# Second cross attention of a fused two-layer block: units taken in halves of 224 query columns

**Profiler page.** The page is one execution under the profiler, slowest core; times in us unless marked ns, Lnnn a source line. Parts: engine busy times, 40 slices in busy tenths (PEclk is TensorE's granted clock), DMA queues, the critical chain, the costliest instruction groups (busy, mean ns, idle before and its releaser), DMA issues.

```text
span 198.0 us, 4174 instructions; the slowest of 8 cores (197.5 to 198.0 us)
## 1 busy us (share of the span) xinstructions
PE 187.2 (95%) x1655; PEld 142.8 (72%) x1655; DVE 108.6 (55%) x241; ACT 113.1 (57%) x278; POOL 54.8 (28%) x58
## 2 busy tenths in 40 slices
PE   8999999989999999999988999989999998989995
PEld 8956667746666645655477999877778786769994
DVE  5269777997576664202062442288988883132421
ACT  2145798247776465764434656423776868843662
POOL 5640655740399980000021300160000010104000
PEclk9999999999999999999999999999999999999999
DMA  6999970000000999949950000599100000000000
GB/s 127 292 253 288 360 157 4 2 0 0 3 2 0 233 195 218 201 87 298 318 236 3 2 0 3 177 311 314 50 0 3 0 3 5 0 3 0 3 0 12
DMA packets 3874, 20.61 MB, mean 104 GB/s; under 512 B 577, under 2 KB 1061, under 8 KB 2831
## 3 DMA queue, kind: packets, MB, share of 16 engines
q1 hardware_dynamic: 3855, 20.35, 37.9%
HBM read 15.68 MB, written 0.06 MB: 79 GB/s over the span
## 4 chain that ended last, share of the span: by engine, by line
PE 75%; DVE 14%; ACT 4%; issue 3%; POOL 3%; DVEq 0%; ACTq 0%; POOLq 0%
PE ps L1050 10%; PE ps L698 8%; PE ps L1338 7%; PE ps L1329 7%; PE ps L116 7%; PE ps L1043 6%; PE ps L1044 5%; PE ps L1252 5%; PE ps L1238 4%; DVE xa_MX L830 2%; DVE xa_MP L841 2%; PE ps L514 2%; PE ps L664 1%; PE ps L241 1%; POOL bg_stat L598 1%
## 5 line engine op out<-in xcount | busy, mean ns | idle before, releaser
L806 ACT ACTIVATE arena<-ps 125x448 f32<-125x448 f32 x96 | 47.8, 543 | 20.9 <-PE ps L1044 13.2
L841 DVE TENSOR_REDUCE xa_MP<-ps 112x1 f32<-112x500 f32 (+1 forms) x66 | 41.2, 673 | 16.3 <-PE ps L698 15.8
L1365 ACT ACTIVATE arena<-ps,consts 128x112 f32<-128x112 f32 x64 | 17.2, 358 | 11.9 <-PE ps L1338 11.9
L184 POOL TENSOR_TENSOR ln_rstd<-ln_var,minus_half 112x1 f32<-112x1 f32 x9 | 5.1, 568 | 59.5 <-DVE ln_var L168 59.5
L116 PE MATMUL ps<-minus_half 128*128 128x128 f32 x132 | 20.4, 306 | 0.9 <-POOL euler L1597 0.9
L1050 PE MATMUL ps<-arena,ytw 125*64 125x448 f32 x96 | 20.7, 552 | 0.0
L116 PEld LDWEIGHTS ps<-minus_half 128*128 128x128 f32 x132 | 19.0, 221 | 1.7 <-POOL euler L1597 0.9
L1043 PE MATMUL ps<-Q,YH 128*125 128x448 f32 x48 | 19.0, 396 | 0.0
L1238 PEld LDWEIGHTS ps<-Q,KS 128*125 128x125 f32 x96 | 15.6, 186 | 4.7 <-issue 1.8
L1238 PE MATMUL ps<-Q,KS 128*125 128x224 f32 x96 | 18.3, 284 | 0.7 <-ACT arena L806 0.4
L1044 PE MATMUL ps<-QM,YLM 128*125 128x448 f32 x48 | 17.5, 366 | 0.0
(11 more groups left out here) (176 smaller groups left out, 291.8 us busy)
## 6 DMA issues: line engine op xcount, KB each, us to landing
W<-in_w SPq DMA_DIRECT2D x4, 2048.0 KB
KS<-W SPq DMA_DIRECT2D x12, 375.0 KB, 6.9
arena<-in_a SPq DMA_DIRECT2D x2, 512.0 KB, 10.6
arena<-in_a SPq DMA_DIRECT2D x1, 1024.0 KB, 8.0
arena<-in_a SPq DMA_DIRECT2D x3, 256.0 KB, 8.8
V<-in_fold SPq DMA_DIRECT2D x1, 768.0 KB, 14.1
arena<-in_ctxT SPq DMA_DIRECT2D x1, 750.0 KB, 10.6
arena<-in_ctx SPq DMA_DIRECT2D x1, 672.0 KB
```

Source lines behind the costliest of these rows:

```text
L806: nc.scalar.activation(K.PT[:, st % 2, i, :], K.ps[0:TT, self.SCORE_BANKS[n % len(self.SCORE_BANKS)], 0:UC], ACT.Exp, scale=self.scale).th ...
L841: nc.vector.tensor_reduce(K.xa_MP[rows, i:i + 1], K.ps[rows, self.MAX_BANKS[n % len(self.MAX_BANKS)], 0:KC], axis=AX.X, op=ALU.max).then_i ...
```

**Timings so far.**

| | before |
|---|---|
| median of 3 runs | 200.03 us |
| profiled execution: its time | 199.79 us |
| its span, slowest core | 198.0 us (197.5 to 198.0 over the cores) |
| TensorE matmul busy, of the span | 187.2 us, 95% |
| ScalarE, VectorE, GpSimd | 57%, 55%, 28% |
| granted clock of TensorE | 1.0 in all slices |
| exponentials of both layers, L806 | 96, 47.8 us |
| values of the second layer, L1252 | 384, 11.9 us |
| maxima, L841 | 66, 41.2 us |

**Computes.**

```python
def _L1_xattn_ref(q, k, v, Wq, bq, Wk, bk, Wv, bv, Wo, bo):      # the layer that changes; 16 heads of 8
    qh = (q @ Wq + bq).reshape(B, LQ, HEADS, D_K).transpose(0, 2, 1, 3)
    kh = (k @ Wk + bk).reshape(B, LKV, HEADS, D_K).transpose(0, 2, 1, 3)
    vh = (v @ Wv + bv).reshape(B, LKV, HEADS, D_K).transpose(0, 2, 1, 3)
    attn = jax.nn.softmax(jnp.einsum('bhqd,bhkd->bhqk', qh, kh) * scale, axis=-1)
    concat = jnp.einsum('bhqk,bhkd->bhqd', attn, vh).transpose(0, 2, 1, 3).reshape(B, LQ, D_MODEL)
    return concat @ Wo + bo
# x is (16, 56, 128), ctx_512 is (16, 1500, 64)
x = x + _L0_xattn_ref(_layernorm(x), ctx_512, ...)   # self attention, FFN, cross attention, FFN
x = x + _L0_ffn_ref(_layernorm(x), ...)              # 8 experts, top 2
x = x + _L1_xattn_ref(_layernorm(x), ctx_512, ctx_512, ...)
x = x + _L1_ffn_ref(_layernorm(x), ...)              # 8 experts, top 1
```

**Modification.** In the second layer a unit is taken in two halves of 224 query columns. A slot takes two key tiles of one half in place of one tile of both; the exponential still has 448 columns, written as two pieces of 224. Maxima go in groups of two blocks, eight in all; only group 0 is reduced before the scores, and 42 maxima in place of 36 go through the slots. The maxima of a second half are transposed and copied in the middle of the unit. Values of a key tile need both halves, so that they come after slots 9 and 11 of a unit and slot 1 of the next (before: after slots 5, 11 and 1, in the last unit 1, 5 and 9). The exponentials' ring has three steps in place of two. At the entry the last value jobs are moved ahead, the three ahead maxima stand before the transpose, and the clock-keeping matmuls are placed anew. The first layer keeps its order.

```diff
-    BANKS = {"k": (1, 6, 0, 1, 0, 1), "y": (1, 0, 4, 2, 2, 2), "v": (3, 5, 3, 7, 7, 7)}
+    BANKS = {"k": (1, 6, 0, 1, 0, 1), "y": (1, 0, 4, 2, 2, 2), "v": (3, 5, 3, 3, 7, 6)}
...
+        self.groups = len(layer.BLOCKS)
+        self.halves = self.groups // UNITS
+        self.spread_at = (1, 2 * self.halves - 1)
...
+        out = K.ps[0:TT, self.SCORE_BANKS[n % len(self.SCORE_BANKS)], 0:UC]
+        if self.halves == 2:
+            half, pair = divmod(t, NTT // 2)
+            if pair == 0:
+                pe.wait_ge(self.row_done, self.row_count(2 * w + half + 1))
+            self.layer.pe_half_scores(out, w, half, pair).then_inc(self.sc_done, 1)
+            return
...
-            if st == 0:
-                for n in range(self.layer.MAX_FIRST):
-                    self.pe_max(pe, n)
             for i in range(STEP_T):
                 self.pe_scores(pe, st, i)
                 at_end = (k, i) == (UNIT_STEPS - 1, STEP_T - 1) and w + 1 < UNITS
                 if at_end:
-                    self.pe_max_rows(pe, w + 1)
+                    self.pe_max_rows(pe, self.halves * (w + 1))
                 else:
+                    if self.halves == 2 and (k, i) == (1, 1):
+                        self.pe_max_rows(pe, 2 * w + 1)
                     for n in self.maxima(w, k, i):
                         self.pe_max(pe, n)
                 for _ in range(self.jobs_at.count((st, i, 0))):
                     self.bg.pe(pe, 1)
-                if (k, i) == (1, 1) and w >= 1:
+                if (k, i) == self.spread_at and w >= 1:
                     self.pe_spread(pe, w - 1)
-                if st >= 1 and (at_end or i == 1 and (k < UNIT_STEPS - 1 or w + 1 == UNITS)):
+                if self.halves == 2:
+                    if (k, i) in ((2, 1), (2, 3)) or (k, i) == (0, 1) and w >= 1:
+                        for half in range(2):
+                            self.pe_values(pe, UNIT_STEPS * w + (i // 2 if k else -1), half)
+                elif st >= 1 and (at_end or i == 1 and (k < UNIT_STEPS - 1 or w + 1 == UNITS)):
                     for half in range(2):
                         self.pe_values(pe, st - 1, half)
...
                 if (k, i) == (UNIT_STEPS - 1, STEP_T - 1) and w + 1 < UNITS:
-                    self.act_max_rows(act, w + 1)
+                    self.act_max_rows(act, self.halves * (w + 1))
+                if self.halves == 2 and (k, i) == (1, 2):
+                    self.act_max_rows(act, 2 * w + 1)
                 act.wait_ge(self.sc_done, n + 1)
-                if st >= 2:
-                    act.wait_ge(self.pv_done, 2 * (st - 2) + i // 2 + 1)
-                nc.scalar.activation(K.PT[:, st % 2, i, :], K.ps[0:TT, self.SCORE_BANKS[n % len(self.SCORE_BANKS)], 0:UC], ACT.Exp,
-                                     scale=self.scale).then_inc(self.exp_done, 1)
+                ring, scores = len(self.layer.PT), K.ps[0:TT, self.SCORE_BANKS[n % len(self.SCORE_BANKS)], 0:UC]
+                if self.halves == 2:
+                    half, pair = divmod(STEP_T * k + i, NTT // 2)
+                    if half == 0 and w >= 1:
+                        act.wait_ge(self.pv_done, 2 * UNIT_STEPS * (w - 1) + pair + 1)
+                    cols, t = slice(UC // 2 * half, UC // 2 * half + UC // 2), 2 * (pair % 2)
+                    exps, scores = self.layer.PT[pair // 2][:, t:t + 2, cols], scores.rearrange("p (t c) -> p t c", t=2)
+                else:
+                    if st >= ring:
+                        act.wait_ge(self.pv_done, 2 * (st - ring) + i // 2 + 1)
+                    exps = self.layer.PT[st % ring][:, i, :]
+                nc.scalar.activation(exps, scores, ACT.Exp, scale=self.scale).then_inc(self.exp_done, 1)
...
-    FIRST_BLOCKS = (0, 2, 1, 3)
+    FIRST_BLOCKS = (0, 1)
     BLOCK = BR
-    BLOCKS = [[UC * w + BR * b for b in range(NBLK)] for w in range(UNITS)]
+    BLOCKS = [[2 * BR * g, 2 * BR * g + BR] for g in range(2 * UNITS)]
...
-    def pe_scores(self, out, w, t):
+    def pe_half_scores(self, out, w, half, pair):
         nc, K, (u, G) = self.K.nc, self.K, self.unit(w)
-        for g in range(2):
-            last = nc.tensor.matmul(out[:, self.GC * g:self.GC * g + self.GC],
-                                    K.KS[:, 2 * G + g, KEYS * u + TT * t:KEYS * u + TT * t + TT],
-                                    K.Q[:, UC * w + self.GC * g:UC * w + self.GC * g + self.GC],
-                                    start=True, stop=True, skip_group_check=True)
+        rows = self.GC * (2 * w + half)
+        for j in range(2):
+            t = KEYS * u + TT * (2 * pair + j)
+            last = nc.tensor.matmul(out[:, self.GC * j:self.GC * j + self.GC], K.KS[:, 2 * G + half, t:t + TT],
+                                    K.Q[:, rows:rows + self.GC], start=True, stop=True, skip_group_check=True)
         return last
...
             xl1.pe_bias(pe)
-            K.keep_clock(1, 5)
+            pe.wait_ge(moe0.acc_done, 6)
+            bg.pe(pe, 1)
             ln_x3.pe(pe)
             K.keep_clock(1, 3)
             xl1.pe_queries(pe)
+            bg.pe(pe, 1)
             K.keep_clock(1, 5)
             xa1.pe_first_max(pe, 0)
+            pe.wait_ge(bg.high_done, len(bg.jobs) - 2)
             xa1.pe_first_max(pe, 1)
+            pe.wait_ge(xl1.qs_done, NB)
             bg.pe(pe, 1)
-            pe.wait_ge(xl1.qs_done, NB)
-            K.keep_clock(xl1.Q_BANK, 4)
-            xa1.pe_first_max(pe, 2)
-            bg.pe(pe, 1)
-            xa1.pe_first_max(pe, 3)
-            K.keep_clock(xl1.Q_BANK, 5)
-            pe.wait_ge(xa1.first_max, 3)
-            bg.pe(pe, 1)
+            pe.wait_ge(bg.high_done, len(bg.jobs) - 1)
+            pe.wait_ge(xa1.first_max, 1)
+            xa1.pe_ahead(pe)
+            K.keep_clock(2, 8)
             xa1.pe_max_rows(pe, 0)
             pe.wait_ge(bg.high_done, len(bg.jobs))
@@ -1785,9 +1824,10 @@
...
             load_table(ACT.Exp)
+            bg.act(act, 1)
             ln_x3.act(act)
             xl1.act_queries(act)
-            bg.act(act, 3)
+            bg.act(act, 2)
             xa1.act_max_rows(act, 0)
```

More of the change, by code:

```diff
@@ L676, in max_of @@
     def max_of(self, n):
-        w = next(w for w in range(1, UNITS) if n < self.max_count(w + 1))
+        w = next(w for w in range(1, self.groups) if n < self.max_count(w + 1))
         return w, n - self.max_count(w)
@@ L684, in maxima @@
         done = self.layer.MAX_FIRST + sum(at[:slot])
-        return range(done, min(done + at[slot], self.max_count(UNITS)))
+        return range(done, min(done + at[slot], self.max_count(self.groups)))
     def pe_max(self, pe, n):
@@ L699, in pe_max, with pe_ahead, dve_ahead @@
                          ).then_inc(self.mx_mm, 1)
+    def pe_ahead(self, pe):
+        for n in range(self.layer.MAX_FIRST):
+            self.pe_max(pe, n)
+    def dve_ahead(self, dve):
+        for n in range(self.layer.MAX_FIRST):
+            self.dve_max(dve, n)
     def pe_max_rows(self, pe, w):
@@ L703, in pe_max_rows @@
         if w == 0:
-            pe.wait_ge(self.first_max, NBLK)
+            pe.wait_ge(self.first_max, len(self.layer.BLOCKS[0]))
         else:
@@ L708, in pe_max_rows @@
             pe.wait_ge(self.row_done, self.row_count(w))
-            if w >= 2:
-                pe.wait_ge(self.layer.finished, w - 1)
+            if w >= 2 * self.halves:
+                pe.wait_ge(self.layer.finished, w // self.halves - 1)
         n, rows = len(self.layer.BLOCKS[w]), self.layer.BLOCK
@@ L724, in pe_scores @@
                 pe.wait_ge(*r)
-        last = self.layer.pe_scores(K.ps[0:TT, self.SCORE_BANKS[n % len(self.SCORE_BANKS)], 0:UC], w, t)
+        last = self.layer.pe_scores(out, w, t)
         last.then_inc(self.sc_done, 1)
@@ L730, in pe_values @@
         w, t = st // UNIT_STEPS, STEP_T * (st % UNIT_STEPS) + 2 * half
-        n = STEP_T * st + 2 * half
-        pe.wait_ge(self.exp_done, n + 2)
+        n = NTT * w + NTT // 2 + t // 2 if self.halves == 2 else STEP_T * st + 2 * half + 1
+        pe.wait_ge(self.exp_done, n + 1)
         if t == 0 and w >= 1:
@@ L738, in pe_values @@
         last = self.layer.pe_values(self.K.ps[:, self.VALUE_BANK, :], w, t,
-                                    self.K.PT[:, st % 2, 2 * half:2 * half + 2, :])
+                                    self.layer.PT[st % len(self.layer.PT)][:, 2 * half:2 * half + 2, :])
         last.then_inc(self.pv_done, 1)
@@ L866, in dve @@
             w, k = divmod(st, UNIT_STEPS)
-            if st == 0:
-                for n in range(self.layer.MAX_FIRST):
-                    self.dve_max(dve, n)
             for i in range(STEP_T):
@@ L909, in __init__ @@
     def __init__(self, K, WQT, WKM, w_loaded, xT, x_ready, wv, wv_last, wv_loaded, lny_g, lny_g_last, lny_b, oT, m_done, filled,
-                 high_ready, low_ready, turned):
+                 high_ready, low_ready, turned, PT):
+        self.PT = PT
         self.wv_last, self.lny_g_last, self.turned = wv_last, lny_g_last, turned
```

(31 more changed lines are left out.)

**Effect.** About level: a run takes 0.26% more time than it did.

The changed kernel takes 200.6 us (median of 20 executions, 199.35 to 201.5), against 199.89 us (median of 20) of the kernel before beside it: ratio 1.0026, 95% interval 1.0014 to 1.0037. It is slower, by about 0.3%. The 20 times fall into two groups. In 14 executions at least one core has a mean granted clock of 0.991; their median is 200.74 us.

A forecast was written before the change was run, and what follows sets the result against it. The prediction took TensorE to bound the kernel, closely coupled to the other two engines. Its terms: 200.0 - 2.7 (entry) + 0.2 (value job) + 1.0 (body) = 198.5 us, range 196.9 to 200.2.

The forecast's parts named there:

- The entry: Layer entry: two blocks reduced, not four, put first scores at about 136.4 us, 2.7 earlier; a value job may return 0.2.
- The mid-unit stop: Middle of each unit: second-half scores wait for a transpose and two copies behind running exponentials; 0.5 us net, four times.
- less 3 x 0.5 us for the lighter unit ends: Unit ends in the body: row copies are halved and sit beside values work, saving 0.5 us three times.
- scores, maxima, values and exponentials keep their amounts: Body of the layer: the amounts of work stay the same, so little change was expected there.
- the forecast of the body: Body of the layer: 2.5 us of stops and lumped values, less 3 x 0.5 us for unit ends, 1.0 us longer.
- The term for values in lumps (0.5 us): Body: values come in three lumps, so ScalarE starves; 0.3 us in the last unit, 0.2 us elsewhere.
- The rival: Body: stop costs 1.0 us, bunched values another 0.1 a unit; body 3.4 us longer, time 200.9 us; slower given 0.15.

**Why the prediction was wrong.**

**What decides the outcome.** The change brings the first scores of the layer 2.7 us forward, and its body (from the first scores to the last values) gives back 2.5 us, above all at four new stops in mid-unit, in which TensorE idles for 3.3 us. What is left is a gain of 0.3 us, as long as all cores keep their clock (median 199.61 us in six of 20 executions, and 199.55 us in 11 of 11 once the last unit's stop is filled with unread matmuls). In the other 14 of 20 executions at least one core falls to half clock, which in the trace happens near 171 us, after the middle stop of the last unit; these take 200.74 us, and so the median is 200.6 us, and the ratio to before 1.0026. Four unread matmuls in that stop took the falls away and gave 199.55 us, 0.18% faster than before; the same four a unit earlier left the falls (9 of 11 executions) and 200.73 us.

**The entry was right.** "2.7 us earlier, 0.2 us back" was forecast: two blocks to reduce in place of four, the clock-keeping matmuls ending as the limit, two row copies. Measured on core 0: 139.16 to 136.43 us, 2.73 us, nothing given back; the clock-keeping matmuls ended at 135.57 us (forecast 135.4).

**The mid-unit stop was right in kind, and about right in size.** Forecast: 0.5 us net, four times. The scores of the second half wait for an exponential and two copies (149.04 to 150.22 us on core 0), and TensorE idles there for 0.61, 0.84, 0.82 and 1.03 us in the four units, 3.3 us in all. Net it is less: with the maxima's turn in mid-unit left out, the body was 1.74 us shorter (36.90 us against 38.64), 0.43 a unit: 0.1 in the first, 0.45 in the middle ones, 0.8 in the last, where 0.49 us of idle stayed even so. With the turn a slot earlier the kernel took 198.54 us and the body was only 0.9 us shorter, since then the last maximum on VectorE ended the wait.

**The step that failed first: "less 3 x 0.5 us for the lighter unit ends".** There was next to nothing to save. This is the chain of waits of the kernel before, at the end of its first unit:

```profile
146.56 0.26 PE ps L713
146.82 0.91 PE ps L1252 x32
147.73 0.41 PE ps L698
148.13 0.37 PE ps L1238 x2
```

Between the transpose (L713) and the next unit's scores (L1238) TensorE never waits: values and a maximum cover the four row copies. The end of the second unit looks the same. Only the third has a wait, in the timeline of the same core (the brackets hold the idle time before, and what ended it):

```profile
165.17 0.26 PE L713 MATMUL ps<-consts,xa_MX 112*4 112x112 f32 x1 [0.38 <-DVE xa_MX L852]
165.36 0.97 PE L1252 MATMUL ps<-arena,V 125*32 125x112 f32 x32
166.66 0.67 PE L1238 MATMUL ps<-Q,KS 128*125 128x224 f32 x4 [0.33 <-ACT Q L791]
```

So the copies cost 0.33 us at one end in place of 0.5 at three, and the whole idle time there was 0.71 us. It is gone after the change, but another step took its place.

**The premise "scores, maxima, values and exponentials keep their amounts".** That holds for the layer as a whole and not for its body. The two blocks of 1500 keys that are no longer reduced ahead of the first scores come back as six maxima in the slots. As all later ones move back, they show as three more in the third unit (12 in place of 9) and three more in the last (3 in place of none). Each takes 0.22 us of TensorE on the chain of waits, so 1.3 us by estimate, and the forecast of the body has no term for them. In the third unit their 0.7 us are as much as the idle time that went away. No run took the six out by themselves, so that their price stays an estimate.

A kernel whose mid-unit turn is left out (the second half subtracts the first half's maxima) has the lighter ends and only 0.49 us of the stop. By the forecast its body would be 1.0 us shorter than before (1.5 less 0.5); it is 36.90 us, 0.7 us longer than 36.18. TensorE is idle for 0.8 us less in it (0.87 against 1.65) and busy for 1.5 us more, of which the six maxima are about 1.3 by the same estimate. By units the 0.7 us are 0.0, 0.3, 0.4 and 0.0; the 0.3 of the second, where the maxima are as many as before, was not isolated.

**The term for values in lumps (0.5 us) did not show as forecast either.** ScalarE was to starve behind them, most of all in the last unit. There TensorE waits for no exponential after the change, apart from the mid-unit stop; before it did so three times (0.22, 0.20 and 0.33 us). Spreading the values out made the kernel slower, 203.9 us.

On TensorE of core 0 the body's 2.46 us are thus 1.8 us more idle time (3.3 in the four stops, less 0.71 at the third unit's end and 0.75 behind exponentials in the last unit) and 0.65 us more work; the forecast had 1.0 us in all.

**The step that was missing: the clock.** The prediction has no term for the granted clock, which was 1.00 before, and did not ask what the stop does to it. In the last unit no maxima are left beyond slot 2, so that nothing fills TensorE around the stop: from 169 to 170 us core 1 completes one matmul. Cores 0, 4, 5 and 6 of the same execution complete one as well, and keep their clock. Whether a core falls afterwards varies between cores and executions of one program (it happened to 23 of 160 cores counted over the 20 executions; in the profiled one to cores 1 and 2 and to none of the other six). With eight cores and the slowest counted, 14% a core becomes 14 of 20 executions. (Of the 23 only the mean clock is on record; the two in the profiled execution lie behind this stop.) The fallen core 1 takes 10.90 us for its last unit against 9.43, and the falls move the median by 1.0 us (199.61 to 200.6). The page "TensorE: Matmul & The Clock Gate" of the Trainium skill, Part 1, says that the clock is set by how busy TensorE has recently been, and that the same kernel meets it in another phase from run to run. The place behind the stop and the spread between executions (14 of 20) agree with that.

**The rival** (the stop at 1.0 us and not 0.5, 200.9 us in all) is near the measured time, in part by luck: net, the stop cost less than half of that (0.43 us), and without the clock's fall the time was 199.6. Its body, 3.4 us longer, was nearer to the measured 2.46 than the forecast's 1.0, but not for its reason alone.

So the sum, step by step: 199.89 - 2.73 + 2.46 = 199.62 us without a fall, measured 199.61 (so close by chance, as the two terms are of one core in one execution each); and 1.0 us for the falls.

**What to carry to other kernels.**

A dependent handover between engines costs what is not covered by other work at that place: read the chain of waits there before crediting a saving, and before moving it to a place with nothing beside it. Work that leaves an entry and turns up in a body needs a price there, if the same engine bounds the body: "the amounts stay the same" has to be counted stage by stage. Where a change opens an idle stretch on TensorE in a unit whose filler work has run out, look at the granted clock of every core in several executions, since the slowest of eight turns a seldom fall into a frequent one; unread matmuls inside the stop cost nothing and took the falls away here.

**What the runs showed of the hardware.**

A block of values, with 32 stationary columns each, between matmuls of the whole array costs about 0.33 us beside the values themselves (0.13 within it, 0.20 on the matmuls behind it). Six small blocks in place of three double ones made a middle unit 1.0 us longer (11.1 us against 10.07), and cores that kept their clock ended at 201.0 us against 197.4. The Trainium skill, "TensorEngine Tiling (Array Packing)", Key Properties, says that a change of tiling mode drains TensorE; the numbers fit, though no run here separates a drain from the other costs of such a change. And the clock stayed at half while TensorE was busy for all of 172 to 174 us on core 1: the fall outlasts the stop that came before it. On that core the clock is back at 1.00 from 175 us on, and the last unit took 10.90 us against 9.43.
